# K/V stage of a transformer layer: the column of 1/std formed on VectorE, and the first loads issued in order of use

### What is the reference?

```python
def _layernorm(x, axis=-1, eps=1e-5):
    m = jnp.mean(x, axis=axis, keepdims=True)
    v = jnp.var(x, axis=axis, keepdims=True)
    return (x - m) / jnp.sqrt(v + eps)

# attention, on h = _layernorm(x)
q = (h @ wq + bq).reshape(B, S, H, D)
k = (h @ wk + bk).reshape(B, S, HKV, D)
v = (h @ wv + bv).reshape(B, S, HKV, D)
...
x = x + out @ wo + bo
# feed-forward, on _layernorm(x): W1, W3, silu, W2 and two chosen low-rank experts per token
x = x + ffn(_layernorm(x))
```

### What was edited?

The store and the read-back through DRAM are gone. `std_column` multiplies the row of 1/std, which stands on all partitions, by an identity matrix four times over, and sums each group of 128 along the free axis, both on VectorE. The key-norm product of the first tile stands after its first V product. GpSimd's first loads wait for earlier pieces to land, so that a few are under way at a time, in the order wk, tile 0, wv, tile 1, tile 2, 3, 4. The sum over wk waits for its ones matrix alone and no longer for all three first constants.

```diff
@@ -83,7 +83,6 @@
 
     out_d = nc.dram_tensor('out_d', [NCH, 128, 2, TD], F32, kind='ExternalOutput').ap()
     xres_d = nc.dram_tensor('xres_d', [2, 128, NCH, TD], F32, kind='Internal').ap()
-    rst_d = nc.dram_tensor('rst_d', [NCK, CK], F32, kind='Internal').ap()
     y1_d = nc.dram_tensor('y1_d', [NCH, 128, 2, TD], F32, kind='Internal').ap()
 
     c_ocf = nc.inline_tensor(np.ones((128, 1), np.float32), name='c_ocf').ap()
@@ -133,6 +132,7 @@
         sqr = [WA.al(f'sqr{i}', [128, 4 * CK], BF16) for i in range(2)]
         rs_t = [WA.al(f'rs{i}', [128, CK], F32) for i in range(2)]
         bvr_sb = WA.al('bvr', [128, 512], F32)
+        dg_sb = WA.al('dg', [128, CK], F32)
 
         rbA = [V_sb[:, 28 * 512 + j * 1024:28 * 512 + (j + 1) * 1024] for j in range(2)]
 
@@ -226,12 +226,12 @@
                   'gate', 'g_e', 'gt_pe', 'gT', 'mk_pe', 'mk_rw', 'mk', 'mk2_pe', 'mk2', 'lo_pe', 'lora']
         names += ['hx1', 'hx3', 's0', 's1', 'd1_pe', 'd3_pe', 'x20', 'x21', 'xo', 'a20_pe', 'a21_pe', 'a2ev0', 'a2ev1',
                   'c2x_pe', 'c2', 'w2_pe', 'w2c_pe', 'dn']
-        names += ['dCon', 'dC1', 'tS0', 'tS1', 'tL0', 'tL1', 'dQ0', 'dQ1', 'dA']
+        names += ['dCon', 'dC0', 'dC1', 'rtok', 'dQ0', 'dQ1', 'dA']
         names += [f'd{t}{p}' for t in ('X0', 'X1', 'K', 'V') for p in range(4)]
         names += [f'dXr{i}' for i in range(3)] + [f'dO{i}' for i in range(NCH // 2)]
         names += [f'dE{i}' for i in range(NEV)] + [f'dF{i}' for i in range(NSL)] + [f'dG{i}' for i in range(NSTG)]
         S = {n: es.enter_context(nc.semaphore(n)) for n in names}
-        d_c1, d_consts = 16 * 3, 16 * 15
+        d_c1, d_consts = 16 * 2, 16 * 15
         blk = es.enter_context(nc.Block())
 
         c_k, c_v = pb[0:4], pb[4:6]
@@ -396,10 +396,11 @@
 
             for p in range(4):
                 e.wait_ge(S[f'dK{p}'], 16)
-                e.wait_ge(S['dC1'], d_c1)
+                e.wait_ge(S['dC0'], 16)
                 for hc in range(4 * p, 4 * p + 4):
                     i = mm(c_v[0][:, 0:512], onb_sb, wk_sb[:, hc * 512:(hc + 1) * 512], hc == 0, hc == NCH - 1)
             i.then_inc(S['wk_sum'], 1)
+            e.wait_ge(S['dC1'], d_c1)
             for hc in range(NCH):
                 i = mm(pb[5][0:32, 0:1], wgt_sb[:, hc * 32:(hc + 1) * 32], ocf_sb, hc == 0, hc == NCH - 1)
             i.then_inc(S['nsw_pe'], 1)
@@ -414,7 +415,6 @@
                 for hc in range(4 * p, 4 * p + 4):
                     i = mm(c_v[1][:, 0:512], onb_sb, wv_sb[:, hc * 512:(hc + 1) * 512], hc == 0, hc == NCH - 1)
             i.then_inc(S['wv_sum'], 1)
-            k_norm(0)
             for j in range(NCK):
                 if j:
                     for kv in range(NKV):
@@ -423,9 +423,11 @@
                             moments(j)
                 for sub in range(4):
                     v_mm(j, sub)
+                    if j == 0 and sub == 0:
+                        k_norm(0)
                     if j < LASTK:
                         sums(j + 1, sub)
-                    if sub == 1 and j:
+                    if j and sub == 1:
                         k_norm(j)
 
             def q_mm(g, half, lo, hi):
@@ -850,10 +852,21 @@
             def v_out(j, sub):
                 n = 4 * j + sub
                 e.wait_ge(S['v_pe'], n + 1)
-                e.wait_ge(S[f'tL{j % 2}'], 16 * (j // 2 + 1))
-                e.wait_ge(S['dCon'], d_consts)
+                e.wait_ge(S['rtok'], 2 * j + 2)
                 e.scalar_tensor_tensor(V_sb[:, n * 512:(n + 1) * 512], c_v[sub % 2][:, 0:512],
                                        rtok[j % 2][:, sub:sub + 1], bvr_sb, op0=ALU.mult, op1=ALU.add).then_inc(S['v_out'], 1)
+
+            def std_column(j):
+                if j >= 2:
+                    e.wait_ge(S['v_out'], 4 * (j - 1))
+                else:
+                    e.wait_ge(S['dCon'], d_consts)
+                e.wait_ge(S['rs'], 3 * j + 3)
+                e.tensor_tensor(dg_sb.rearrange('p (t n) -> p t n', t=4), ln_rows(j).rearrange('p (t n) -> p t n', t=4),
+                                idb_sb.rearrange('p (o n) -> p o n', o=1).to_broadcast([128, 4, 128]),
+                                op=ALU.mult).then_inc(S['rtok'], 1)
+                e.wait_ge(S['rtok'], 2 * j + 1)
+                e.reduce_sum(rtok[j % 2], dg_sb.rearrange('p (t n) -> p t n', t=4), axis=AXX).then_inc(S['rtok'], 1)
 
             def own_ln(j, p):
                 xv = x_view(j)[:, 4 * p:4 * p + 4, :]
@@ -874,8 +887,8 @@
             moments(0)
             for kv in range(NKV):
                 k_out(0, kv)
+            std_column(0)
             centre(wv_sb, c_v[1], 'wv_sum', 'wv_ctr')
-            k_norm(0)
             for j in range(NCK):
                 if j:
                     for kv in range(NKV):
@@ -886,9 +899,10 @@
                         if j <= 2:
                             own_ln(j - 1, kv)
                     k_out(j, NKV - 1)
+                    std_column(j)
                 for sub in range(4):
                     v_out(j, sub)
-                    if sub == 1 and j:
+                    if sub == (1 if j else 0):
                         k_norm(j)
 
             def q_evac(g, half):
@@ -1220,8 +1234,8 @@
                 rs = ln_rows(j)
                 e.wait_ge(S['mom_pe'], j + 1)
                 if j >= 2:
-                    e.wait_ge(S[f'tS{j % 2}'], 16 * (j // 2))
                     e.wait_ge(S['k_mul'], 4 * (j - 1))
+                    e.wait_ge(S['rtok'], 2 * (j - 2) + 1)
                 act(rs, mn_b[:, 0:CK], AF.Square).then_inc(S['rs'], 1)
                 e.wait_ge(S['m_var'], j + 1)
                 act(rs, rs, AF.Ln).then_inc(S['rs'], 1)
@@ -1362,26 +1376,49 @@
 
         @blk.gpsimd
         def _(e):
+            def load_w(dst, src, tag, p):
+                e.dma_start(out=dst[:, p * 2048:(p + 1) * 2048],
+                            in_=src[:, p * 2048:(p + 1) * 2048]).then_inc(S[f'd{tag}{p}'], 16)
+
+            def load_own(j, p):
+                src = x_tiles[j].rearrange('p (c n) -> p c n', c=NCH)
+                e.dma_start(out=x_view(j)[:, 4 * p:4 * p + 4, :],
+                            in_=src[:, 4 * p:4 * p + 4, :]).then_inc(S[f'dX{j}{p}'], 16)
+
             def load_x(j):
-                src = x_tiles[j].rearrange('p (c n) -> p c n', c=NCH)
-                if j < 2:
-                    for p in range(4):
-                        e.dma_start(out=x_view(j)[:, 4 * p:4 * p + 4, :],
-                                    in_=src[:, 4 * p:4 * p + 4, :]).then_inc(S[f'dX{j}{p}'], 16)
-                    return
-                if j >= 5:
-                    e.wait_ge(S['v_pe'], 4 * (j - 3) + 4)
-                e.dma_start(out=x_view(j), in_=src).then_inc(S[f'dXr{(j - 2) % 3}'], 16)
-
-            def load_kv(dst, src, tag):
-                for p in range(4):
-                    e.dma_start(out=dst[:, p * 2048:(p + 1) * 2048],
-                                in_=src[:, p * 2048:(p + 1) * 2048]).then_inc(S[f'd{tag}{p}'], 16)
-
-            load_kv(wk_sb, wk_h, 'K')
-            load_x(0)
-            load_kv(wv_sb, wv_h, 'V')
-            for j in range(1, NCK):
+                e.dma_start(out=x_view(j), in_=x_tiles[j].rearrange('p (c n) -> p c n', c=NCH)).then_inc(
+                    S[f'dXr{(j - 2) % 3}'], 16)
+
+            for p in range(3):
+                load_w(wk_sb, wk_h, 'K', p)
+            e.wait_ge(S['dK0'], 16)
+            load_w(wk_sb, wk_h, 'K', 3)
+            for p in range(4):
+                if p < 3:
+                    e.wait_ge(S[f'dK{p + 1}'], 16)
+                else:
+                    e.wait_ge(S['dX00'], 16)
+                load_own(0, p)
+            for p in range(4):
+                if p < 3:
+                    e.wait_ge(S[f'dX0{p + 1}'], 16)
+                else:
+                    e.wait_ge(S['dV0'], 16)
+                load_w(wv_sb, wv_h, 'V', p)
+            for p in range(4):
+                if p < 3:
+                    e.wait_ge(S[f'dV{p + 1}'], 16)
+                else:
+                    e.wait_ge(S['dX10'], 16)
+                load_own(1, p)
+            e.wait_ge(S['dX11'], 16)
+            load_x(2)
+            e.wait_ge(S['dXr0'], 16)
+            load_x(3)
+            e.wait_ge(S['dXr1'], 16)
+            load_x(4)
+            for j in range(5, NCK):
+                e.wait_ge(S['v_pe'], 4 * (j - 3) + 4)
                 load_x(j)
             e.wait_ge(S['v_pe'], 24)
             for g in range(2):
@@ -1431,22 +1468,14 @@
 
         @blk.sync
         def _(e):
-            for dst, src in ((onb_sb, c_onb), (ocf_sb, c_ocf), (wgt_sb, wgt_h)):
+            e.dma_start(out=onb_sb, in_=c_onb).then_inc(S['dC0'], 16)
+            for dst, src in ((ocf_sb, c_ocf), (wgt_sb, wgt_h)):
                 e.dma_start(out=dst, in_=src).then_inc(S['dC1'], 16)
             for dst, src in ((selm_sb, c_selm), (selq_sb, c_selq), (bk_sb, bk_h), (bvr_sb, bv_h),
```

(9 more changed lines are left out.)

### What does the profiler show before the change?

The page is one execution under the profiler, slowest core; times in us unless marked ns, Lnnn a source line. Parts: engine busy times, 40 slices in busy tenths (PEclk is TensorE's granted clock), DMA queues, the critical chain, the costliest instruction groups (busy, mean ns, idle before and its releaser), DMA issues.

```text
span 2503.6 us, 31818 instructions; the slowest of 8 cores (2495.2 to 2503.6 us)
## 1 busy us (share of the span) xinstructions
PE 2357.3 (94%) x11348; PEld 1018.7 (41%) x11348; DVE 823.8 (33%) x1503; ACT 625.1 (25%) x788; POOL 78.3 (3%) x148
## 2 busy tenths in 40 slices
PE   5599998888888889999999999999999999999999
PEld 2234433333333334444444444444444444444444
DVE  3142245554545314433333333111233333333111
ACT  3144426666666523211111111000011111110000
POOL 1000000000000000000000000000000000000000
PEclk9799999999999989999999999999999999999999
DMA  9503211011133573042234432877244322443863
GB/s 159 93 13 64 43 17 18 18 18 18 18 72 60 101 182 114 9 95 57 48 74 80 80 59 36 168 165 177 61 80 80 61 53 50 78 76 64 182 156 92
DMA packets 58343, 193.44 MB, mean 77 GB/s; under 512 B 11304, under 2 KB 15912, under 8 KB 50000
## 3 DMA queue, kind: packets, MB, share of 16 engines
q0 software_dynamic: 23808, 139.99, 31.7%
q1 hardware_dynamic: 34384, 51.41, 6.6%
HBM read 306.18 MB, written 25.18 MB: 132 GB/s over the span
## 4 chain that ended last, share of the span: by engine, by line
PE 84%; DVE 5%; DMA 4%; issue 3%; ACT 3%; DVEq 0%; SPq 0%; ACTq 0%; POOL 0%; POOLq 0%
PE pq L336 84%; DMA gl_rtok<-rst_d 2%; ACT wc_p L1209 2%; DMA dw_ev<-xo_oc 1%; DVE wc_qv L933 1%; DMA wkv_wk<-wk_h 1%; DVE wc_q L900 0%; DVE wc_qv L929 0%; DVE wc_acc L965 0%; DVE wc_lhi L974 0%; DVE wc_csq L905 0%; DVE wc_p L946 0%; DVE gl_qmx L909 0%; ACT gl_qmx L1209 0%; ACT wc_rl L1209 0%
## 5 line engine op out<-in xcount | busy, mean ns | idle before, releaser
L336 PE MATMUL pq<-dv_xln,dw_wsl 128*128 128x512 bf16 x3584 | 810.1, 379 | 0.1
L336 PEld LDWEIGHTS pq<-dv_xln,dw_wsl 128*128 128x128 bf16 x3584 | 350.2, 98 | 424.4 <-issue 3.5
L1209 ACT ACTIVATE ds_s<-pq 128x512 bf16<-128x512 f32 x224 | 122.2, 595 | 1132.0 <-PE pq L336 1132.0
L336 PE MATMUL pq<-dx_x2s,dw_wsl 128*128 128x512 bf16 x1792 | 390.4, 379 | 1.7 <-DVE ds_x L1144 1.4
L1209 ACT ACTIVATE wc_p<-pq,gl_nb 128x1024 bf16<-128x1024 f32 (+4 forms) x288 | 293.8, 1041 | 134.3 <-PE pq L336 132.7
L1144 DVE TENSOR_TENSOR ds_x<-ds_s,pq 128x512 bf16<-128x512 bf16 x108 | 74.3, 688 | 650.5 <-PE pq L336 639.2
L336 PEld LDWEIGHTS pq<-dx_x2s,dw_wsl 128*128 128x128 bf16 x1792 | 175.0, 98 | 214.2 <-issue 4.1
L336 PE MATMUL pq<-wc_p,pp_V 128*128 128x512 bf16 (+3 forms) x576 | 163.0, 365 | 17.9 <-DVE wc_p L946 11.1
L336 PE MATMUL pq<-dp_c,dw_wsl 128*128 128x512 bf16 x512 | 149.5, 379 | 1.7 <-DVE dp_d L1102 1.7
L1175 DVE TENSOR_TENSOR dx_stg<-pq,dx_stg 128x512 f32<-128x512 f32 x64 | 41.5, 687 | 331.3 <-PE pq L336 305.3
L336 PE MATMUL pq<-pp_xlnown,wc_wq 128*128 128x512 bf16 x512 | 142.8, 383 | 0.0
(11 more groups left out here) (164 smaller groups left out, 1635.5 us busy)
## 6 DMA issues: line engine op xcount, KB each, us to landing
dw_wsl<-w_h POOLq DMA_DIRECT2D x56, 1216.0 KB, 9.3
dw_wsl<-w2b_h POOLq DMA_DIRECT2D x16, 960.0 KB, 10.4
dw_wsl<-w2a_h POOLq DMA_DIRECT2D x16, 896.0 KB, 8.8
wa_xr<-x_tiles POOLq DMA_DIRECT2D x6, 2048.0 KB, 41.4
wc_wq<-wq_h POOLq DMA_DIRECT2D x16, 512.0 KB, 5.1
dw_ev<-xo_oc SPq DMA_DIRECT2D x32, 256.0 KB, 3.6
wo_w<-wo_h POOLq DMA_DIRECT2D x16, 512.0 KB, 13.8
xres_d<-dw_ev SPq DMA_DIRECT2D x32, 256.0 KB, 2.8
```

What stands on the lines that cost most here:

```text
L336: return e.matmul(out, w, x, start=start, stop=stop, skip_group_check=True)
L1209: return e.activation(out=out, in_=src, func=func, **kw)
```

### How fast was the old version?

| what | value |
|---|---|
| median of 3 runs | 2507.53 us (2505.83 to 2507.74) |
| profiled execution, its own time | 2505.11 us |
| its span on the slowest core (core 1) | 2503.6 us |
| spans of the eight cores | 2495.2 to 2503.6 us |
| TensorE matmul busy | 2357.3 us, 94% |
| VectorE busy | 823.8 us, 33% |
| ScalarE busy | 625.1 us, 25% |
| chain that ended last, TensorE | 84% of the span |
| chain that ended last, read-back of `rtok` | 2% of the span |

### Faster or slower?

Faster: a run takes 1.0% less time than it did.

The kernel took 2480.55 us (median of four runs) against 2506.68 us for the kernel before on the same chip: 26.1 us less, ratio 0.9896 with a 95% interval of 0.9876 to 0.9915.

What follows compares the result with a forecast made beforehand. The prediction took TensorE, starved by the wait for the 1/std column and then a chain of work, as the bound. Net gain 29.3 - 1.4 - 0.5 + 2.0 = 29.4 us gave 2478 us, range 2470 to 2486.

Steps and rivals of the forecast that it cites:

- The main cause: Third V product of the first tile: removing its wait for the 1/std column and the slow clock behind saves 29.3 us.
- the two VectorE passes ahead of the centring of wv: Before the first V product: two added VectorE passes over 128x512 fp32 cost about 1.4 us.
- the key-norm product: First tile: moving the first key-norm product behind the first V product costs some 0.5 us by estimate.
- The term that failed: Centring of wk: ordered loads bring wk earlier, saving 2 us of the 3.65 us TensorE idled.
- the cost of the later tiles' columns: Later tiles: each column costs VectorE 1.4 us, beside matmuls that set the pace.
- The work behind: Everything after the wait: a chain of TensorE work that should shift as a whole.
- a small transfer standing behind the early loads: Column read-back from DRAM: its 43.77 us read as a tiny transfer queued behind early loads, DMA nearly full until about 97 us.
- The way to the other side: First loads: three pieces at a time idle DMA, wv or second tile some 35 us late, 2513 us; slower given 0.02.

### Why was the prediction right, and where it was not?

**The main cause.** TensorE's third V product no longer waits for the column of 1/std. Before, TensorE stood idle for 26.51 us, and the product then ran at a granted clock of 0.56, mostly the lower of the two levels (6.38 us against 3.63 us); after, it starts without a wait and takes 3.63 us. The forecast took out just this, 26.51 + 2.75 = 29.3 us, and it was right: over eight cores the variance of the second tile begins 28.2 us earlier, and the kernel is 26.1 us faster. With the column formed on VectorE and the loads as before, the kernel took 2483.49 us against 2509.03 us, 25.5 us less.

**What was added.** The forecast set 1.4 us for the two VectorE passes ahead of the centring of wv (half of the 2.48 us it cites for four would be 1.24), and 0.5 us for the key-norm product. They took 0.68 and 0.69 us, and the centring began 1.39 us after the first of them; the product took 0.40 us. As costs these were right, but only a part of them reached the end: the first V product began 1.3 us later than before (mean of eight cores) and ran 5.25 us instead of 6.04, at a granted clock of 0.67 instead of 0.56 on the cores shown, so the second V product began 0.7 us later. Why it ran faster was not tested.

**The term that failed.** The forecast counted 2.0 us for an earlier wk, out of the 3.65 us that TensorE waited for its last two pieces. It was worth nothing: the last piece is summed at 21.24 us against 21.29 us (mean of eight cores), and on the core shown the waits are 2.08 and 1.07 us against 2.36 and 1.29. The pieces of wk were already first in the queue; that asking for fewer of the others did not bring them sooner fits this. Even a sooner wk would have met the next limit: on six of the eight cores, before as after, the first K product waits for tile 0 as well (0.93 to 2.17 us before, 1.07 to 2.19 after).

**What luck there was.** Without the failed term the sum is 29.3 - 1.4 - 0.5 = 27.4 us, and the K/V stage ended 27.2 us earlier; but that nearness is partly luck. Over eight cores the wait was 26.5 us and the slow product behind it cost 2.4, together 28.9; of the added work 0.7 us was left, which gives the 28.2 us at the second tile. The last 1.05 us went in the second tile (the lead is 28.2 us at its variance, 27.2 at that of the third and of every later tile), and the forecast had put the cost of the later tiles' columns at nothing, beside matmuls that set the pace. TensorE waited no longer there (2.08 us for ScalarE's squares in both kernels), but in the 6 us behind that wait the granted clock was 0.72 on all eight cores after and on three before, where the other five had 1.00: by estimate 6 x 0.28 x 5/8 = 1.05 us on average, which is the whole of it. With the column on VectorE and the loads as before it was again all eight cores; in the three kernels that kept the round trip and were fast all the same, 8 of 24 cores. Why is not shown.

**The end.** The work behind was to shift as a whole. It nearly did: 27.2 us at the end of the K/V stage, 25.0 us at the end of the span (means over cores), 26.1 us in the medians. The later stages give back some 2 us: the lead is still 26.4 us when the feed-forward's first products begin (1001 us before) and 25.0 us by 1557 us. What costs it there was not isolated.

**Why the read-back was slow.** The forecast read 43.77 us as a small transfer standing behind the early loads, with the DMA engines full until about 97 us. Full they were (share 1.00 from 62.6 to 97 us), but the read-back did not stand behind the loads: its 4-byte packets took turns with theirs, one for one. From 68 to 96 us the loads moved 317 packets, 14.7 KB each, and the read-back 298, 10.6 a microsecond; at that pace 512 elements need 48 us. When the same loads came in packets a quarter as large, each tile in four pieces and nothing else changed, 38 elements a microsecond went through, the read-back landed in 19.45 us, and the kernel took 2480.83 us against 2506.68 us. When tiles 2 to 4 waited for the column, it landed within 8.2 us and the kernel took 2477.92 us against 2509.03 us. The Trainium skill, page "DMA: Bandwidth & Descriptors", section "Queues, rings and completion order", states that a DMA engine goes round robin between the queues it has work for, packet by packet; the trace agrees (317 against 298 packets, as the profile counts them).

**Why the parts do not add up.** Loads in order with the round trip kept also gave the gain (2483.0 us against 2509.03 us), but not because few pieces were under way: the last third of the column's packets came through in the moment when tile 2 had run out and tile 3 was not yet asked for. With tiles 2 to 4 asked for together the ratio to the kernel before was 0.9986, and the eight cores of one execution spread from 2467.1 to 2507.5 us, the read-back landing at 76.56 us on the fastest and at 101.21 us on the slowest. Of the two parts, the column on VectorE is what the gain rests on: it does not depend on what the DMA engines do. The order is worth nothing beside it that these runs can show; 2 us would be within their noise.

**The way to the other side.** The forecast gave 2513 us for the case that three pieces at a time leave the DMA engines idle. They were not starved: the 76 to 102 us stretch moves 153 GB/s against 136 GB/s before, and after tile 0's first piece TensorE waits no more than 1.33 us for a load on any core in the first 105 us.

### What carries over to other kernels?

A small scattered transfer beside big loads costs as many turns as it has elements, and a turn is as long as one packet of the loads: count both packets before calling it a 2 KB transfer. Three ways lead out, and here they were worth about the same (ratios of 0.9882, 0.9863 and 0.9886, their intervals overlap): keep the value on the chip, ask for the big loads after it, or make their packets smaller. On one chip the second, a single added wait, took 2477.28 to 2480.15 us and the first 2481.47 to 2483.96, so the smallest edit was at least as good. When a change has two halves, run each alone; here both had nearly the whole gain, and only a third run showed that one of them owed it to a gap between two loads.

### What did the hardware show that was not expected?

The DMA engines shared their turns between the two queues by packets and not by bytes: 298 packets of 4 bytes took 1.3% of the engines' time beside 317 packets of 14.7 KB that took 100.3%, so the small queue paid in waiting and not in work. Splitting each tile's load in four raised the small queue's rate from 10.6 to 38 packets a microsecond, while the engines moved 159 GB/s against 167. And the idle stretch cost clock as well: over 76 to 102 us the granted clock was 0.58 before, with TensorE busy for 0.18 us, and 1.00 after. Even a wait of 2.08 us was followed by a lower clock on some cores and not on others: 0.72 over the next 6 us on all eight after, on three of eight before.
